# GpSimd's bias adds and weight subtractions behind VectorE's h, at two places of a two-layer transformer block

## What was changed

GpSimd gets two more waits, one in front of the bias adds of layer 1's cross-attention and one in front of those of its feed-forward. `h_dve` counts VectorE's four steps of `h_out` (scale, round, subtract, subtract) over the norms, so that 4 * 9 is the last step of norm 8 and 4 * 10 the last one of norm 9.

```diff
         norm_std(8)
+        pool.wait_ge(h_dve, 4 * 9)
         add_bias(4, 0)
         do_split("out4_0", "out4_1")
         for g in range(HP // 2 - 1):
             cross_normalise(pool, "pool", 4, g)
         do_split("ff1_0", "ff1_1")
         norm_std(9)
+        pool.wait_ge(h_dve, 4 * 10)
         add_bias(5, 0)
         do_split("out5_0")
```

## What the kernel has to compute

```python
attn_in = _adaln(x, cond, ln1_w, ln1_b, g1_w, g1_b, b1_w, b1_b)
x = _attn(attn_in, attn_in, sa_wq, sa_wkv, sa_wo, sa_bo) + x
cross_in = _adaln(x, cond, ln1_w, ln1_b, g1_w, g1_b, b1_w, b1_b)
ctx_n = _ln(context, ca_lnc_w, ca_lnc_b)
x = _attn(cross_in, ctx_n, ca_wq, ca_wkv, ca_wo, ca_bo) + x
ffn_in = _adaln(x, cond, ln2_w, ln2_b, g2_w, g2_b, b2_w, b2_b)
h = jax.nn.gelu(ffn_in @ ff_w1 + ff_b1, approximate=False)
x = h @ ff_w2 + ff_b2 + x
```

## Where the time went without the edit

| what | value |
|---|---|
| time, median of 3 runs | 379.65 us (378.43 to 381.11) |
| time of the profiled execution | 379.8 us |
| its span, core 0 (the slowest) | 377.3 us |
| spans of all cores | 373.0 to 377.3 us |
| TensorE matmul busy | 354.3 us (94%) |
| VectorE busy | 286.6 us (76%) |
| ScalarE busy | 239.0 us (63%) |
| GpSimd busy | 203.7 us (54%) |
| chain that ended last, by engine | PE 70%, DVE 12%, ACT 7%, POOL 6% |
| mean granted TensorE clock, core 0 | 1.000 |

### Profiler output for the unedited kernel

How to read it: one execution, slowest core, us unless ns; L and a number is a source line. 1 busy time by engine, 2 the same in 40 slices (tenths; PEclk the granted TensorE clock), 3 DMA queues, 4 the chain that set the end, 5 groups by cost and what they waited for, 6 DMA issues and landing times.

```text
span 377.3 us, 7050 instructions; the slowest of 8 cores (373.0 to 377.3 us)
## 1 busy us (share of the span) xinstructions
PE 354.3 (94%) x2530; PEld 288.0 (76%) x2530; DVE 286.6 (76%) x626; ACT 239.0 (63%) x566; POOL 203.7 (54%) x296
## 2 busy tenths in 40 slices
PE   4699999999999999999999999899999988988987
PEld 3687767868777776887899999767776657788976
DVE  1867489797898998378887889899888976579472
ACT  1457678486877787338856426458888998433472
POOL 3299603630305983163758739868488952354660
PEclk9999999999999999999999999999999999999999
DMA  6393002333002152004101511300011111230000
GB/s 155 145 295 116 3 0 111 83 115 111 3 3 111 50 219 68 2 3 165 43 0 43 178 47 57 113 2 20 37 56 44 42 58 56 111 115 0 2 0 30
DMA packets 8833, 26.53 MB, mean 70 GB/s; under 512 B 1216, under 2 KB 2528, under 8 KB 8800
## 3 DMA queue, kind: packets, MB, share of 16 engines
q1 hardware_dynamic: 8512, 25.87, 21.0%
q10 hardware_dynamic: 288, 0.21, 0.3%
HBM read 25.82 MB, written 0.26 MB: 69 GB/s over the span
## 4 chain that ended last, share of the span: by engine, by line
PE 70%; DVE 12%; ACT 7%; POOL 6%; DMA 2%; issue 2%; SPq 0%; DVEq 0%; ACTq 0%; POOLq 0%
PE bank L607 32%; PE bank L729 11%; PE bank L716 11%; PE bank L696 8%; PE bank L943 3%; ACT probs L1305 3%; DMA x<-x_dram 2%; POOL qk_or_ff_low L453 2%; POOL rstd L478 1%; PE bank L919 1%; ACT probs L1319 1%; PE bank L932 1%; DVE neg_max L1929 1%; POOL v_or_xq_w_low L453 1%; PE bank L1032 1%
## 5 line engine op out<-in xcount | busy, mean ns | idle before, releaser
L1305 ACT ACTIVATE probs<-bank,neg_max 128x512 f32<-128x512 f32 x96 | 65.6, 696 | 12.3 <-DVE neg_max L1806 12.1
L1806 DVE TENSOR_REDUCE neg_max<-bank 128x1 f32<-128x512 f32 x96 | 61.1, 678 | 9.3 <-PE bank L696 9.2
L1312 ACT ACTIVATE probs_t_or_rot<-bank 128x512 f32<-128x512 f32 x72 | 41.6, 603 | 27.4 <-PE bank L716 27.2
L716 PEld LDWEIGHTS bank<-ident,probs 128*128 128x128 f32 x384 | 42.0, 140 | 15.7 <-issue 8.7
L716 PE MATMUL bank<-ident,probs 128*128 128x128 f32 x384 | 52.5, 278 | 1.2 <-ACT probs_t_or_rot L1312 0.7
L729 PE MATMUL bank<-probs_t_or_rot,v_or_q 128*64 128x256 f32 x384 | 46.7, 385 | 0.2
L453 POOL TENSOR_TENSOR qk_or_ff_low<-stage,qk_or_ff_high 128x256 fp32r<-128x256 f32 x54 | 40.9, 788 | 6.5 <-DVE h_low L1598 6.1
L1826 DVE TENSOR_SCALAR probs<-probs,recips 128x512 f32<-128x512 f32 x64 | 39.9, 628 | 1.1
L607 PE MATMUL bank<-h_high,qk_or_ff_high 128*128 128x256 f32 (+1 forms) x150 | 38.2, 336 | 2.6 <-ACT h_t L1227 1.1
L729 PEld LDWEIGHTS bank<-probs_t_or_rot,v_or_q 128*64 128x64 f32 x384 | 25.8, 136 | 15.3 <-issue 4.8
L607 PE MATMUL bank<-h_low,qk_or_ff_high 128*128 128x256 f32 (+1 forms) x150 | 35.4, 318 | 2.0 <-DVE h_low L1598 2.0
(11 more groups left out here) (165 smaller groups left out, 834.8 us busy)
## 6 DMA issues: line engine op xcount, KB each, us to landing
stage<-w_out_dram SPq DMA_DIRECT2D x12, 512.0 KB, 3.5
stage<-w_qk_dram SPq DMA_DIRECT2D x7, 512.0 KB, 4.0
stage<-w_ff_dram SPq DMA_DIRECT2D x6, 512.0 KB, 3.6
stage<-ada_w_dram SPq DMA_DIRECT2D x5, 512.0 KB, 4.3
stage<-w_v_dram SPq DMA_DIRECT2D x4, 512.0 KB, 4.5
stage<-w_xq_dram SPq DMA_DIRECT2D x4, 512.0 KB, 3.3
stage<-ctx_k_dram SPq DMA_DIRECT2D x4, 384.0 KB, 3.5
stage<-ctx_v_dram SPq DMA_DIRECT2D x4, 384.0 KB, 3.7
```

The lines of the kernel that those rows point to most:

```text
L716: ins = pe.transpose(bank[TURN_BANKS[i % 2]][:, jt * P:jt * P + P], probs[:, i, jt * P:jt * P + P], ident[:, :])
L1305: act.activation(probs[:, i, :], bank[SCORE_BANKS[i]][:, :], ACT.Exp, bias=neg_max[:, n % 8:n % 8 + 1], scale=1.0, accum_out=sums[:, n % 8 ...
L1312: act.activation(probs_t(nq)[:, i % 2, :, it * P:it * P + P], bank[TURN_BANKS[i % 2]][:, :].rearrange("p (j i) -> p j i", j=JT), ACT.Copy) ...
L1806: dve.tensor_reduce(neg_max[:, n % 8:n % 8 + 1], bank[SCORE_BANKS[i]][:, :], AX.X, ALU.max, negate=True).then_inc(z.neg_max, 1)
```

## On the chip

Run time went down by 0.5%.

| what | before | after |
|---|---|---|
| time, median of 21 runs each | 379.51 us | 377.36 us |
| ratio after to before | | 0.995, 95% interval 0.9932 to 0.9969 |
| span of each core in the profiled execution | 373.0 to 377.3 us | 370.5 to 373.7 us |
| norm 8, VectorE's four steps of `h_out` | 2.86 us | 1.67 us |
| from there to the four steps of norm 9 | 29.22 us | 29.22 us |

A forecast was written before the change was run, and what follows sets the result against it. The prediction took TensorE's waits for low h at two places to be on the path that ends last: 2.2 us gained, 0.2 us charged, sum 2.0 us, giving 377.6 us, with 376.3 to 379.2 holding it 8 times in 10.

The forecast's parts named there:

- the stretch is GpSimd's traffic: Before cross-attention, VectorE's four h steps take 2.86 us against 1.67 at kernel start; GpSimd's work stretches all-SBUF instructions, 1.19 us.
- about 1.1 us per place, on the path that ends last: Before cross-attention and feed-forward, TensorE's wait for low h shrinks by some 1.1 us each, 2.2 us together.
- the later work costs the cross-attention nothing: In the cross-attention, GpSimd's bias adds and subtractions start some 2 us later but are wanted far later: no charge.
- the charge of 0.2 us in the feed-forward: GpSimd's moved bias adds and subtractions end about 367.9, the output product would be ready at 367.7: 0.2 us charged.
- The way to end slower: Moved subtractions meet VectorE's share and first feed-forward subtractions, both crawl, output product waits over 2.5 us: 380.2 us.

## Review

### Why the prediction was right in its sign and size, and where a step missed

**The main cause.** While GpSimd reads operands from SBUF, VectorE's rounding and subtractions, whose operands all lie in SBUF, wait inside their own durations when they meet it. Before the change GpSimd's bias adds and weight subtractions ran alongside the four steps (scale, round, subtract, subtract) with which VectorE makes h, at two places: norm 8, in front of the cross-attention, and norm 9, in front of the feed-forward. Rounding took 0.55 us in place of 0.29, the subtractions 0.83 and 0.94 in place of 0.43 and 0.42; the scaling, which reads PSUM, took 0.54 us with the bias adds beside it and without. Since TensorE waits for the last of the steps, each of the two places lost 1.18 to 1.19 us. Moving GpSimd's work behind h gave that back twice, 2.37 us; 0.73 us was lost again in the feed-forward. The touched stretch, from the start of norm 8's steps to VectorE's last residual add, went from 46.28 to 44.64 us, and the measured time fell by 0.5%, 1.9 us (1.2 to 2.6).

**Right: the stretch is GpSimd's traffic.** The prediction read this from one comparison, the same four steps at 1.67 us early in the kernel, where GpSimd was at rest, and 2.86 us here. The rows of the kernel before show the two engines taking turns at norm 8 (core 0, single instructions of both):

```profile
328.69 0.73 POOL L485 TENSOR_TENSOR x<-x,out_bias 128x256 f32<-128x256 f32 x1
329.03 0.55 DVE L1593 CAST h_high<-h_t 128x256 fp32r<-128x256 f32 x1
329.38 0.78 POOL L453 TENSOR_TENSOR out_w_low<-stage,out_w_high 128x256 fp32r<-128x256 f32 x1
329.61 0.83 DVE L1595 TENSOR_TENSOR h_low<-h_t,h_high 128x256 fp32r<-128x256 f32 x1
330.13 0.90 POOL L453 TENSOR_TENSOR out_w_low<-stage,out_w_high 128x256 fp32r<-128x256 f32 x1
```

The rounding step ends 0.15 us after the GpSimd instruction that ran when it began, and each subtraction 0.28 us after, on all eight cores. Runs confirmed the reading: with only the wait in front of the cross-attention, norm 8 took 1.67 us and norm 9 still 2.85 in the same kernel; with the bias adds put back in their old place, only the rounding step, the one that met them, was long. Additions into a tile that nothing reads brought the long subtractions back (0.72 and 0.83 us), while memsets that ran the whole time left them at 0.43 and 0.42. In one point the prediction's words were too wide: it let these instructions stretch "while GpSimd works", and beside memsets the subtractions did not.

The Trainium skill, "SBUF — State Buffer", section "Who interferes with whom", says that a VectorE instruction with two SBUF inputs contends with a GpSimd instruction that reads SBUF and not with one that only writes it, and that the second to start is blocked until the first is through. The kernel with memsets and the one with additions agree (0.42 against 0.83 us for the same subtraction).

It works in both directions, and who comes first decides. In the feed-forward of the kernel after, VectorE's own 1024-wide subtraction began at 358.99 and took 1.22 us; GpSimd's first bias add came to it at 359.16. It is seen alone in this timeline of core 1:

```profile
359.16 1.65 POOL L485 TENSOR_TENSOR x<-x,out_bias 128x256 f32<-128x256 f32 x1 [2.73 <-DVE h_low L1600]
```

It lasted 1.65 us, where two of them together take 1.43 us in the cross-attention. Before the change GpSimd was there first, VectorE's subtraction took 1.75 us, and GpSimd's next one waited for it in turn (core 0):

```profile
363.07 0.91 POOL L453 TENSOR_TENSOR out_w_low<-stage,out_w_high 128x256 fp32r<-128x256 f32 x1
363.31 1.75 DVE L1552 TENSOR_TENSOR out_w_low<-stage,out_w_high 128x1024 fp32r<-128x1024 f32 x1
363.94 1.73 POOL L453 TENSOR_TENSOR out_w_low<-stage,out_w_high 128x256 fp32r<-128x256 f32 x1
```

**Right: about 1.1 us per place, on the path that ends last.** The prediction took TensorE's wait at both places to be on that path and to shrink by 1.1 us each. The steps became 1.19 and 1.18 us shorter. From the start of norm 8 to the start of norm 9 the gain arrived undiminished: between the end of norm 8's steps and the start of norm 9's lie 29.22 us before and after.

**Right: the later work costs the cross-attention nothing.** GpSimd's subtractions there end at 335.22 on core 1, and the output product that reads them starts at 344.12.

**Missed in size: the charge of 0.2 us in the feed-forward.** The prediction saw that GpSimd's subtractions might end just after TensorE was ready for the output product, and put the gap at 0.2 us (367.9 against 367.7). The product began 0.65 us late, and the stretch behind norm 9 grew by 0.73, from 11.35 to 12.08 us. Counted from the start of norm 9's steps, GpSimd was done 0.24 us later than charged, the product could have begun 0.11 us earlier than charged, and it began 0.10 us after GpSimd's end, which had not been charged at all; where the gap is the difference of two times that nearly meet, each tenth counts in full. GpSimd's bias adds and subtractions took 5.86 us where 5.64 had been charged: the bias adds 2.36 in place of 1.43, because VectorE's 1024-wide subtraction was now ahead of them, the subtractions 3.55 in place of 4.21, a figure that held the 1.73 us of the held-up subtraction above. With the subtractions put ahead of the bias adds, they were done 1.2 us before the product needed them, the stretch fell back to 11.34 us and the whole one to 43.9 us, at a measured 0.9941 (0.9916 to 0.9966) of the kernel before. The stretch shows the cause of the loss; the time alone does not tell this kernel from the one with the change (0.995).

**The way to end slower** that the prediction named, both engines crawling over each other in the feed-forward until the output product waits over 2.5 us, existed as a mechanism and came to 0.65 us.

That the forecast of 377.6 us lies so near the measured 377.4 is partly luck: the gain was larger than forecast (2.37 against 2.2 us) and the loss larger too (0.73 against 0.2), so the trace's own sum is 1.64 us where 2.0 was forecast. The medians moved by 1.8 us (379.1 to 377.3), and the measured 1.2 to 2.6 us hold both sums.

### What to carry to other kernels

When the same instruction has two durations in one trace, look at what GpSimd was doing beside the long ones: VectorE's blocked time is counted as busy (0.94 us for a subtraction of 0.42) and stands in its row as duration, not as a wait. Where VectorE is on the path and GpSimd has slack, let GpSimd wait, but order what is released afterwards by its deadline: here the weights were wanted before the bias, and putting them first saved 0.7 us more in the touched stretch, which the times could not show. A timeline of the touched stretch, repeated on eight cores, settles differences of 0.1 us that a median of runs cannot.

### What the runs showed of the hardware that had not been expected

GpSimd's memsets, ten in a row, slowed VectorE's SBUF-to-SBUF subtraction not at all (0.42 us), but its rounding copy from 0.29 to 0.42 us, and the memset that began beside the copy took 0.45 us in place of 0.31, on all eight cores. So two instructions of VectorE that lie side by side are held by different work of GpSimd, and the copy and the memset held each other up. That the memsets might hold the copy had been allowed for; that it would hold one of them had not. And a GpSimd addition whose two inputs are the same tile took about 0.61 us for 128x256, where a bias add, with two different tiles and its result in one of them, took 0.73 (0.57 against 0.69 us from start to start); no run here tells which of the differences does it.
